# The first stage of a two-layer block as one list of steps

### Which function is being tuned?

```python
Q = (X @ Wq.T + bq).reshape(B, S, H, d_head) * scale      # 16 heads of 16
K = (X @ Wk.T + bk).reshape(B, S, H, d_head) * scale
V = (X @ Wv.T + bv).reshape(B, S, H, d_head)
scores = jnp.where(causal, einsum('bqhd,bkhd->bhqk', Q, K), -inf)
attn = softmax(scores)
out = einsum('bhqk,bkhd->bqhd', attn, V).reshape(B, S, D)
return out @ Wo.T + bo
...
x = x + _layernorm(_L0_attn_ref(_layernorm(x), ...))
x = x + _layernorm(_L0_ffn_ref(_layernorm(x), ...))       # int8 weights, silu gate
x = x + _layernorm(_L1_attn_ref(_layernorm(x), ...))
x = x + _layernorm(_L1_ffn_ref(_layernorm(x), ...))       # ternary weights, gelu
```

### What was edited?

One list of steps now gives each engine its order in the first stage. T is a transpose of a chunk, S and N its statistics and normalisation, L its low half, W the weights' low half; q and v are jobs ("a" and "b" their halves); P and M a pair of pieces and of maxima; A the sum of a ternary weight; R the row maxima of quad 0; b the bias; w the sum of weights. The q and k of the first eight heads (0.0, 0.1, 1.0, 1.1) come first, jobs rotate through three banks of PSUM, ScalarE copies v without its bias, and bv times Wo is added into bo, since the rows of a softmax sum to one. Loads of the other weights come later in the queue, and widening the int8 weights goes from ScalarE to GpSimd, between the masks of quads 0 and 1.

```diff
-        JOBS = [("q", 2, 3), ("v", 2, 1), ("q", 3, 0), ("q", 3, 1), ("v", 3, 0), ("q", 3, 2), ("q", 3, 3), ("v", 3, 1)]
+        STEPS = []
+        for word in (
+                "T:0 T:1 qa:0.1 S:0 S:1 N:0 N:1 qb:0.1 q:0.0 qa:1.0 qb:1.0 q:1.1 W:0 L:0 S:2 L:1 v:0.1 S:3 N:2 r:2 qa:0.2 v:0.0 "
+                "qb:0.2 v:1.0 r:3 q:0.3 va:1.1 T:2 L:2 qa:1.2 vb:1.1 qb:1.2 q:1.3 P:0 q:2.0 N:3 P:1 M:0 q:2.1 M:1 P:2 M:2 T:3 M:3 "
+                "L:3 P:3 v:2.0 P:4 M:4 q:2.3 M:5 q:2.2 P:5 M:6 q:3.0 P:6 va:2.1 vb:2.1 P:7 qa:3.1 P:8 M:7 M:8 va:3.0 P:9 qb:3.1 "
+                "vb:3.0 P:10 M:9 qa:3.2 M:10 M:11 P:11 M:12 qb:3.2 A:0 P:12 M:13 A:1 qa:3.3 P:13 M:14 qb:3.3 P:14 R:0 P:15 M:15 "
+                "va:3.1 M:16 M:17 P:16 P:17 vb:3.1 b:0 w:0 P:18 P:19").split():
...
+        LOADS_AT = []
+        for word in (
+                "x:0 x:1 x:2 x:3 store:0.0 store:0.1 store:1.0 store:1.1 wo:0 stacks:0 i8:0 stacks:1 w12:0 store:1.3 store:0.2 "
+                "store:0.3 w12:1 store:1.2 store:3.0 store:2.0 store:2.1 store:2.2 wl:0 stacks:2 store:3.1 store:2.3 store:3.3 "
+                "store:3.2 rows:0 small:0").split():
...
+            return ps[:, (2, 3, 7)[job[j] % 3], :]
...
                 def copy_v(c, half):
-                    dve.wait_ge(v_made, 2 * c + half + 1)
...
-                            1.0 / (XS * WS), bv_b[:].rearrange("p (h d) -> p h d", d=DH), ALU.mult, ALU.add)
+                    act.wait_ge(job_made, job[j] + 1)
+                    for i in range(2):
+                        last = nc.scalar.activation(
+                            v_aug[:, TC * c + 2 * half + i, 0:HEADS * VW].rearrange("p (h e) -> p h e", e=VW)[:, :, 0:DH],
+                            bank_of(j)[:, i * D:(i + 1) * D].rearrange("p (h d) -> p h d", d=DH), ACT.Copy, scale=1.0 / (XS * WS))
...
                 def rstd(var, dst, scale, done):
-                    then(pool, "pool", nc.gpsimd.tensor_scalar(dst, var, EPS, None, ALU.add))
-                    last = nc.gpsimd.tensor_tensor(dst, dst, minus_half[:, 0:dst.shape[1]], ALU.pow)
-                    if scale != 1.0:
-                        then(pool, "pool", last)
-                        last = nc.gpsimd.tensor_scalar(dst, dst, scale, None, ALU.mult)
+                    then(pool, "pool", nc.gpsimd.tensor_scalar(dst, var, scale ** -2, EPS * scale ** -2, ALU.mult, ALU.add))
+                    nc.gpsimd.tensor_tensor(dst, dst, minus_half[:, 0:dst.shape[1]], ALU.pow).then_inc(done, 1)
...
+                def widen(n, dst):
+                    pool.wait_ge(i8_loaded, 48)
+                    nc.gpsimd.tensor_copy(dst[:].rearrange("p a b -> p (a b)"), i8[:, n, :]).then_inc(i8_cast, 1)
...
                 for i in range(NQUADS):
                     for k, u in enumerate(DIAGS):
                         n = i * NU + u
+
                         if i == 0 and k == TC:
+                            widen(0, wg16)
+                            widen(1, wu16)
+                        elif i == 1 and k == TC:
+                            widen(2, wd16)
+                            thresholds()
+                            scales()
+                        elif i == 2 and k == TC:
+                            pool.wait_ge(act_step, 2)
+                            pool.wait_ge(bo_made, 1)
+                            bias_parts(0, bo_b)
+                            bias_parts(1, b2_b)
+                        elif i == 3 and k == TC:
                             pool.wait_ge(wl_hi_done, 1)
```

More of the change, by code:

```diff
@@ L218, in sandwich, with bank_of @@
         qk16 = sb(ph, "qk16", [P, 2, 4, KC, CH], F16)
[L219 to L222, removed]
+        ps_t = [ps[:, at:at + KC, :] for at in (0, 4, 0, 0)]
+        STEPS = []
+        for word in (
[4 rows of a table added]
+                "va:3.1 M:16 M:17 P:16 P:17 vb:3.1 b:0 w:0 P:18 P:19").split():
+            kind, at = word.split(":")
+            STEPS.append((kind, *(int(n) for n in at.split("."))))
+        LOADS_AT = []
[3 more added lines that the diff above has]
+                "store:3.2 rows:0 small:0").split():
+            kind, at = word.split(":")
+            LOADS_AT.append((kind, *(int(n) for n in at.split("."))))
+        JOBS = [(s[0][0], *s[1:]) for s in STEPS if s[0] in ("q", "qa", "v", "va", "b", "w")]
+        job = {j: n for n, j in enumerate(JOBS)}
+        q_use = {j[1:]: n for n, j in enumerate(j for j in JOBS if j[0] == "q")}
+        v_use = {j[1:]: n for n, j in enumerate(j for j in JOBS if j[0] == "v")}
+        last_of = [max(n for j, n in job.items() if j[0] in "qv" and j[1] == c) for c in range(NC)]
+        def bank_of(j):
+            return ps[:, (2, 3, 7)[job[j] % 3], :]
         stats_done = sem("p0_stats_done")
@@ L231, in sandwich @@
         w0_done = sem("w0_done")
-        qk_made = sem("qk_made")
+        job_made = sem("job_made")
+        bv_made = sem("bv_made")
+        bo_made = sem("bo_made")
+        bo_loaded = sem("bo_loaded")
         qk_t32 = sem("qk_t32")
@@ L566, in gather @@
                     sp.wait_ge(attn_done, i + 1)
+                    if i == 0:
+                        sp.wait_ge(i8_cast, 3)
                     b, g = divmod(i, NQ)
@@ L607, in _ @@
[L607 to L611, removed]
+                for s in LOADS_AT:
+                    kind, at = s[0], s[1:]
+                    if kind == "x":
+                        if at[0] >= CB:
+                            sp.wait_ge(qkv_w_loaded, 48)
+                        load_x(*at)
+                    elif kind == "store":
+                        store_qk(at[0], at[1:])
+                    elif kind == "stacks":
+                        stacks(*at, 0, 1)
+                    elif kind == "rows":
+                        max_rows(*at)
+                    elif kind == "wo":
+                        sp.dma_start(wo_sb[:], wo.rearrange("(k p) n -> p k n", p=P)).then_inc(wo_loaded, 16)
+                        sp.dma_start(bo_b[:], bo.partition_broadcast(P)).then_inc(bo_loaded, 16)
+                    elif kind == "w12":
+                        w, blocks = ((w1t, KC), (w2t, FB))[at[0]]
+                        sp.dma_start(w12f[:, at[0], :].rearrange("p (k n) -> p k n", k=blocks),
+                                     w.rearrange("(k p) n -> p k n", p=P)).then_inc(tern_loaded, 16)
+                    elif kind == "i8":
+                        sp.wait_ge(w0_done, 1)
+                        for n, w in enumerate((wg, wu, wd)):
+                            sp.dma_start(i8_words[:, n, :].rearrange("p (k n) -> p k n", n=w.shape[1]),
+                                         w.rearrange("(k p) n -> p k n", p=P)).then_inc(i8_loaded, 16)
+                    elif kind == "wl":
+                        sp.dma_start(wlf[:], w2.rearrange("(k p) n -> p k n", p=P)).then_inc(wl_loaded, 16)
+                    else:
+                        for dst, src in ((sg_sb, sg), (su_sb, su), (b1_sb, b1), (bl_sb, b2qkv)):
+                            sp.dma_start(dst[:], src).then_inc(small_loaded, 16)
+                        for dst, src in ((sd_b, sd), (b2_b, b2)):
+                            sp.dma_start(dst[:], src.partition_broadcast(P)).then_inc(small_loaded, 16)
@@ L799, in scores @@
                             pe.wait_ge(xt_lo_done, NC)
-                            pe.wait_ge(qk_t32, 4 * NC)
-                            pe.wait_ge(v_done, 2 * NC)
+                            pe.wait_ge(qk_t32, len(q_use))
+                            pe.wait_ge(v_done, len(v_use))
+                            pe.wait_ge(bo_made, 1)
+                            pe.wait_ge(wsum_done, 1)
                     n = 2 * (i * NU + u) + pair
@@ L850, in turn, with take_bank, make_qk @@
                     pe.wait_ge(consts, 3)
-                    if c >= 1:
-                        pe.wait_ge(xt_lo_done, c)
+                    if c >= 2:
+                        pe.wait_ge(xt_lo_done, (1, 3)[c - 2])
                     for i in range(TC):
                         for k in range(KC):
-                            last = nc.tensor.transpose(ps_t[:, k, i * P:(i + 1) * P], xn[:, c % 2, i, k * P:(k + 1) * P],
+                            last = nc.tensor.transpose(ps_t[c][:, k, i * P:(i + 1) * P], xn[:, c % 2, i, k * P:(k + 1) * P],
                                                        ident[:])
                     last.then_inc(turned, 1)
-                def make_qk(c, u, between=0):
-                    n = 4 * c + u
-                    if u == 0:
+                def take_bank(j):
+                    if job[j] >= 3:
+                        held = JOBS[job[j] - 3]
+                        if held[0] == "q":
+                            pe.wait_ge(qk_t32, q_use[held[1:]] + 1)
+                        elif held[0] == "v":
+                            pe.wait_ge(v_done, v_use[held[1:]] + 1)
+                        elif held[0] == "b":
+                            pe.wait_ge(bo_made, 1)
+                        else:
```

(194 more changed lines are left out.)

145 lines of the change are left out of this document (22 added, 123 removed).

### What did one profiled run look like?

The page is one execution under the profiler, slowest core; times in us unless marked ns, Lnnn a source line. Parts: engine busy times, 40 slices in busy tenths (PEclk is TensorE's granted clock), DMA queues, the critical chain, the costliest instruction groups (busy, mean ns, idle before and its releaser), DMA issues. The chain is left out here.

```text
span 509.7 us, 9221 instructions
## 1 busy us (share of the span) xinstructions
PE 447.8 (88%) x3418; PEld 220.0 (43%) x3418; DVE 380.2 (75%) x794; ACT 306.3 (60%) x470; POOL 244.6 (48%) x342
## 2 busy tenths in 40 slices
PE   1899969999999999998788959999899989889995
PEld 1464422323333333323232526746457444447774
DVE  4958987898989898989914373778856757885665
ACT  2377736686868686878568532254542646686662
POOL 5854727212333323242553291374674223497984
PEclk9999967999999999999999998999999989899999
DMA  8946500021313131311111310000000000000112
GB/s 268 319 144 183 165 21 0 3 68 44 88 44 88 44 88 44 88 44 28 41 25 44 67 21 0 1 2 0 2 0 1 1 1 0 3 1 1 42 40 85
DMA packets 23772, 27.35 MB, mean 54 GB/s; under 512 B 7312, under 2 KB 18576, under 8 KB 23728
## 3 DMA queue, kind: packets, MB, share of 16 engines
q1 hardware_dynamic: 22624, 25.85, 18.1%
q10 hardware_dynamic: 1104, 0.92, 0.7%
HBM read 17.97 MB, written 6.55 MB: 48 GB/s over the span
## 5 line engine op out<-in xcount | busy, mean ns | idle before, releaser
L1375 DVE TENSOR_REDUCE parts<-ps 128x1 f32<-128x512 f32 (+2 forms) x288 | 179.1, 683 | 22.1 <-PE ps L782 21.2
L1082 ACT ACTIVATE probs<-ps 128x1024 f32<-128x1024 f32 (+1 forms) x192 | 143.6, 815 | 50.0 <-PE ps L807 49.7
L1256 POOL TENSOR_SCALAR_AFFINE_SELECT probs<-probs 128x512 f32<-128x512 f32 x64 | 43.6, 683 | 123.5 <-ACT probs L1082 123.5
L828 PE MATMUL ps<-probs,v_aug 128*32 128x512 f32 (+3 forms) x768 | 83.7, 509 | 3.6 <-POOL probs L1256 2.3
L782 PE MATMUL ps<-k_st,q_st 48*128 48x128 f16 (+2 forms) x640 | 77.2, 269 | 9.1 <-DVE parts L1375 7.3
L1147 POOL TENSOR_TENSOR h_lo<-h,h_hi 128x512 f16<-128x512 f32 x64 | 74.6, 1196 | 10.7 <-ACT h_hi L467 8.9
L807 PE MATMUL ps<-q_st,k_st 50*128 50x512 f16 (+3 forms) x384 | 58.9, 337 | 9.1 <-ACT probs L1082 7.0
L782 PEld LDWEIGHTS ps<-k_st,q_st 48*128 48x128 f16 x640 | 33.3, 96 | 59.0 <-DVE parts L1375 33.4
L952 ACT ACTIVATE act_out<-ps,sg_sb 128x512 f32<-128x512 f32 x32 | 22.0, 687 | 50.2 <-PE ps L669 50.2
L807 PEld LDWEIGHTS ps<-q_st,k_st 50*128 50x128 f16 x384 | 16.6, 95 | 57.1 <-ACT probs L1082 43.7
L1365 DVE SCALAR_TENSOR_TENSOR h<-ps,su_sb,act_out 128x512 f32<-128x512 f32 x32 | 23.4, 738 | 21.4 <-ACT act_out L952 20.5
(11 more groups left out here) (162 smaller groups left out, 866.6 us busy)
## 6 DMA issues: line engine op xcount, KB each, us to landing
qk_scratch<-qk SPq DMA_DIRECT2D x32, 128.0 KB
rec_b<-rec_scratch SPq DMA_DIRECT2D x32, 128.0 KB, 2.7
x<-in_x SPq DMA_DIRECT2D x4, 512.0 KB, 7.7
q_st<-qk_scratch SPq DMA_DIRECT2D x16, 128.0 KB, 2.7
k_st<-qk_scratch SPq DMA_DIRECT2D x16, 128.0 KB, 2.4
attn<-o_sb SPq DMA_DIRECT2D x32, 64.0 KB, 2.3
out_x<-x SPq DMA_DIRECT2D x3, 512.0 KB, 2.9
w12f<-in_w1t SPq DMA_DIRECT2D x1, 1024.0 KB, 12.5
```

Of the source, the lines that this page charges most:

```text
L828: last = nc.tensor.matmul(ps_o[32 * h:32 * h + 32, at:at + w], v_aug[:, tile, VW * head:VW * head + 32], probs[:, n % 3, h, 0:w], start=j ...
L1082: nc.scalar.activation(probs[:, n % 3, 2 * pair:2 * pair + 2, 0:w], ps_s[:, pair, :, 0:w], ACT.Exp, scale=0.25 / (QS * QS)).then_inc(exp_d ...
L1256: nc.gpsimd.affine_select(out=tri, in_=tri, compare_op=ALU.is_ge, fill=0.0, base=0, pattern=[[0, QUAD], [1, P]], channel_multiplier=-1).th ...
L1375: nc.vector.tensor_reduce(dst, src, axis=AX_X, op=ALU.max).then_inc(max_read, 1)
```

### What were the times without the change?

| | |
|---|---|
| median time | 511.28 us |
| the profiled execution's own time | 511.41 us |
| its span | 509.7 us |
| TensorE busy (matmuls) | 447.8 us, 88% of the span |
| VectorE busy | 380.2 us, 75% |
| ScalarE busy | 306.3 us, 60% |
| GpSimd busy | 244.6 us, 48% |
| mean granted TensorE clock | 0.969 |
| moved by DMA | 27.35 MB |

### What did the forecast say?

The prediction took TensorE to set the pace up to the first maximum and VectorE from there, both nearly full in the changed kernel's stretch of maxima. Sum: 511.3 - 3.5 - 0.3 = 507.5 us, range 504.0 to 510.5 us.

### Faster or slower?

Slower: a run takes 2.0% more time than it did.

| | before | changed |
|---|---|---|
| median time | 511.22 us (6 runs) | 520.50 us (6 runs, 518.36 to 524.56) |
| ratio | 1 | 1.020, 95% interval 1.0168 to 1.0232 |
| the profiled execution's span | 509.7 us | 519.7 us |
| first maximum read by VectorE | 41.98 us | 42.57 us |
| row maximum of quad 0 | 66.42 us | 72.31 us |

What follows compares the result with a forecast made beforehand.

Steps and rivals of the forecast that it cites:

- The step that failed: After the row maximum of quad 0: the 6.2 us to the first exponential and the quads behind it would only shift.
- the moment of the first maximum: VectorE's first read of maxima: near 35 us instead of 41.98, from four jobs and two transposes less, 5.2 + 2 us.
- the start at 14.9 us: TensorE's first product of weights, taken at 14.9 us, with two transposes already done ahead of the first job.
- the pace of 0.21 us: TensorE's matmuls from the first product on: one every 0.21 us, so a q or k job of six takes 1.3 us.
- The stretch of maxima: From first maximum to row maximum of quad 0: about 28 us on TensorE and again on VectorE, both nearly full.
- a small gain: Row maximum of quad 0 at 62.5 to 63.5 us, 3 to 4 us sooner.
- The rival that I named: Masks of the quads: GpSimd's widening delays products and maxima, some 6 us lost over three quads, 513.5 us; slower 0.09.
- The 0.3 us for one GpSimd operation less in each reciprocal root: Scaled reciprocal roots: one GpSimd operation less in each may give 0.3 us.

### Why was the prediction wrong?

**The main cause.** The changed kernel loads the second layer's attention weight (768 KB) and the stacks of quad 2 (768 KB) among the last stores of q and k, ahead of the row maxima of quad 0. The maxima go in two small transfers, and these are what the first scores wait for. They were issued 2.7 us after they were ready, and the first scores started 4.3 us after the second was issued; from 78 to 82 us no engine computed. With the two loads moved behind them, and nothing else, these became 0.03 and 1.3 us, the way from row maximum to first exponential fell from 11.0 to 5.3 us, and the ratio to the kernel before from 1.020 to 1.008. That drop of the ratio is 6.2 us, about two thirds of the loss. With all weights loaded at the start and the stacks left where they were, the way was 5.4 us and the ratio 1.005, so the stacks can stay there once the weights are gone.

**The step that failed.** The prediction said that what follows the row maximum of quad 0, 6.2 us to the first exponential and the quads behind it, would only shift. The quads did (22.5 us from the first exponential to the next row maximum, before and after). The 6.2 us did not: they became 11.0. The diff showed the two loads ahead of the row maxima in the queue; I priced each engine and left the load queue out. A second step failed as well, the moment of the first maximum.

**The first maximum.** Predicted near 35 us by counting TensorE's jobs ahead of it, measured at 42.57 us (41.98 before). The count was right: from the first product of weights to the end of the jobs TensorE took 19.8 us, and 26.7 us to the first piece before, 6.9 us less where 7.2 were predicted. But the prediction kept the start at 14.9 us and took it as a saving that two transposes, one more than before, are done ahead of the first job. With the second one VectorE's normalisation of chunk 1 (4.15 us) came ahead of the low halves that the first product waits for, and this started at 18.86 us, 4.0 us late. TensorE's work was done at 38.6 us, and then the pieces waited 3.3 us for q and k to go through DRAM. Load queue and TensorE of the changed kernel:

```profile
18.86 0.58 PE L920 MATMUL ps<-xt_hi,w_hi 128*128 128x512 f16 x1 [1.64 <-DVE xt_lo L1489]
...
25.55 5.50 SPq L614 DMA_DIRECT2D qk_scratch<-qk  x8
...
35.66 2.18 SPq L565 DMA_DIRECT2D q_st<-qk_scratch  x4
37.88 1.99 SPq L565 DMA_DIRECT2D k_st<-qk_scratch  x4
...
41.93 0.60 PE L818 MATMUL ps<-k_st,q_st 48*128 48x512 f16 x2 [3.30 <-DMA k_st<-qk_scratch]
```

Eight stores of 128 KB are issued in 5.5 us, the last has landed at 35.7 us, and only then can eight loads of the stacks be issued. The kernel before issued its first stack at 35.64 us, the same moment. From the first product to that moment it is 16.8 us, and 20.7 us before. So from the first product on the new order was 3.9 us shorter, and the start, 4.0 us later, took all of it back. TensorE's granted clock was 0.50 from 42 to 44 us, behind its wait of 3.3 us: the lower of its two levels (1.2 GHz). One more reading was wrong: in the kernel before, matmuls did not follow one another every 0.21 us from 14.9 us on. The first job's six came every 0.43 us, and the pace of 0.21 us was reached at 20.9 us.

**The stretch of maxima.** Predicted 28 us, measured 29.7 us (24.4 before). This size was right, and as the first maximum did not move, it made a loss of what was to be a small gain: the row maximum came at 72.3 us instead of 66.4. VectorE, which paced the stretch before, waited 6.0 us in it for TensorE instead of 0.5.

**What is left.** With the two loads moved the first maximum comes at 41.09 us, no later than before, but the row maximum at 70.3 us, and the kernel is still 2 to 6 us slower than before. So what is left lies in the stretch of maxima: 29.2 us there, 24.4 before, and 29.1 to 30.6 us in every kernel that I tried. Four jobs (5.2 us of TensorE) stand behind the first piece that stood ahead of it. That this load on TensorE is the rest is argued, not shown, and one run speaks against it as the only cause: with two of the q jobs moved ahead of the first pieces the stretch still took 29.8 us, as ScalarE waited 4.9 us for stores in it. Taking ScalarE's wait away by early loads left the row maximum at 71.5 us, and an earlier first job at 70.8 us, each alone. No run removed two of these waits at once with the jobs moved, so how they share it stays open. No run put the whole start back to 14.9 us with the normalisations as they were, so what the late start costs is open too.

**The rival that I named** was GpSimd widening int8 weights between masks, with products late. It did not happen. Each of the two widenings took 1.9 us, and GpSimd then stood idle for 9.3 us until ScalarE's exponentials let it make the next mask:

```profile
92.32 1.89 POOL L1285 CAST wg<-attn 128x2048 f16<-128x2048 int8 x1
94.15 1.90 POOL L1285 CAST wu<-attn 128x2048 f16<-128x2048 int8 x1
105.38 0.63 POOL L1326 TENSOR_SCALAR_AFFINE_SELECT probs<-probs 128x512 f32<-128x512 f32 x1 [9.33 <-ACT probs L1134]
```

The 0.3 us for one GpSimd operation less in each reciprocal root was not measured by itself; the operation that is gone took 0.25 us in the kernel before.

**The cost of transfers in line.** The slow landing is what one would read from the Trainium skill, "DMA: Bandwidth & Descriptors", section "Two DMAs through the same engine are not ordered": within one queue of one DMA engine, descriptors start in order. The traces agree: the same two transfers of 8 KB let the scores start 4.3 us after issue behind the two loads and the eight stores (1 MB) that these had held up, and 1.3 us with the loads moved. No run here tells waiting in line from sharing the DMA engines' rate.

### What carries over to other kernels?

When work is reordered, follow the load queue as an engine of its own: for each transfer on the chain that gates a stage, ask what stands ahead of it in the queue and what is still in flight when it is issued. Weights that are needed late can be loaded early, while nothing waits, or behind the transfer that gates the stage, but not just ahead of it. And before work is moved to bring a stage forward, follow the chain that lets the stage begin from its first link; here the first product came 4.0 us later and the way through DRAM behind it ended at the same moment in both orders, while the moved jobs filled the stretch that followed.

### What did the runs show of the hardware?

VectorE and GpSimd took longer side by side. In the changed kernel VectorE's four normalisations of 128x256 took 1.35 us in all for chunk 0 and 4.15 us for chunk 1, when GpSimd was setting memory; in the kernel before those of chunk 1 took 2.65 us, beside shorter settings of memory and a mask. The mask that GpSimd made right behind, beside VectorE's low half of the weights, took 2.37 us instead of 0.86 us before the change. DVE and POOL of the changed kernel:

```profile
11.04 4.15 DVE L1481 TENSOR_SCALAR xn<-x,mv,rstd 128x256 f32<-128x256 f32 x4 [0.27 <-POOL rstd L1158]
...
10.95 2.88 POOL L1230 MEMSET k_st<- 128x1024 f32 x3
...
15.19 2.37 POOL L1234 TENSOR_SCALAR_AFFINE_SELECT behind<-behind 128x768 bf16<-128x768 bf16 x1
```

The change had moved these memsets from ahead of the statistics to beside them. The Trainium skill, "SBUF — State Buffer", section "Terms", has VectorE and GpSimd arbitrate for a shared pair of ports, where the loser blocks for a whole instruction; the two durations, about three times as long side by side, agree with it. What it costs the kernel is not shown. It lies on the chain to the first product, and with the first q job moved ahead of it, the second transpose waited 1.33 us for this normalisation, against 0.30 us in the kernel before.

GpSimd turned 128x2048 int8 into f16 in 1.89 us, as fast as ScalarE had in the kernel before (1.89 us), while its multiplication of 128x1536 f32 by a constant took 4.09 us.
